# T5 attention values projected feature-major and turned by TensorE transposes, in a vision tower on eight cores

## The chip, the cores and the metric

One Trainium2 chip, all eight cores, one launch. The 16 images are split two to a core, and no core talks to another. The time is the device time of the slowest core in microseconds (us); for the kernel before it is 270.96 us, the median of 3 runs (270.64 to 270.99).

## What is computed

A tokenizer (16 x 16 patches, two layer norms, a class token in front), a linear attention block, a T5 encoder of four layers, a second attention block with 196 stored tokens, and a mixture of experts. Everything is float32. An image has N = 65 tokens, so a core holds T = 130; the width is D = 192. The change lies in the T5 layers:

```python
for i in range(L):                                   # L = 4, H = 12 heads of DK = 64
    nx = t5_layer_norm(h, ln1[i])
    q = (nx @ attn_q[i]).reshape(b, s, H, DK)
    k = (nx @ attn_k[i]).reshape(b, s, H, DK)
    v = (nx @ attn_v[i]).reshape(b, s, H, DK)
    scores = jnp.einsum('bqhd,bkhd->bhqk', q, k) + bias
    attn = jax.nn.softmax(scores, axis=-1)
    ctx = jnp.einsum('bhqk,bkhd->bqhd', attn, v).reshape(b, s, H * DK)
    h = h + ctx @ attn_o[i]
    nx = t5_layer_norm(h, ln2[i])
    y = jax.nn.relu(nx @ ffn_wi[i]) @ ffn_wo[i]      # layers 1 and 3 add 8 gelu experts, top 2
    h = h + y
```

`attn_v[i]` is 192 x 768: it gives 768 value features for each token.

## The kernel before

**Layout.** Activations are stored feature-major: `ug` (the stream times the gain of the norm, not yet divided by the root mean square) is [128 partitions, 2 chunks, 130 tokens]. Chunk 0 has features 0 to 127, chunk 1 has features 128 to 191, stored twice, in partitions 0 to 63 and 64 to 127, so that two products of 64 rows can stand in the array at once. A weight of 192 x 768 has its first 128 rows as 768 columns and the last 64 rows as two halves of 384 columns, one in each half of the partitions.

**Products.** `mm(dst, lhs, rhs, ...)` (L1207) loads `lhs` as the stationary operand and streams `rhs`. A float32 product leaves two records on TensorE, a transpose one. Query and key columns come from `project0` (chunk 0, three products of 128 x 128 weights by 130 tokens) and `project1_both` (chunk 1, both halves, six products of 64 rows in pairs): the weights are stationary, the result is feature-major, three tiles of 128 features to one PSUM bank (`bank[:, b]`).

**Values before.** They are needed token-major (`v`: [65 tokens, image, 768]), so the tokens are stationary: `values0(h, i)` has 65 tokens of `ug` chunk 0 as the stationary operand and 384 weight columns streaming, for half h of the heads and image i; `values1(i)` adds chunk 1 for both halves of the heads at once. The four results stand in banks 4 to 7 (`VBANK`), and ScalarE's `values(u)` copies each to `v`, times the token's inverse root mean square (`rcol`).

**Attention of a layer.** The work is cut into four units u = (half of the heads, image). Each goes through:

- `scores(u)` on PE: 12 products of 64 x 65 by 65, into banks 0 and 1 (u even) or 2 and 3 (u odd).
- `biased(u)` and `largest(u)` on DVE: scale, add the bias, write `P`; the maximum of each head.
- `subtracted(u)` on POOL: `P` less the maximum.
- `exp(u)` on ACT.
- `transposed(u)` on PE: six transposes of 65 x 65 into bank u; then DVE copies them to `PT`.
- `contexts(u)` on PE: sums by a product with ones, and six products with `v`, in bank 4 + u; then ACT's `inverse_sums(u)` and a multiplication on DVE into `cT`.

**Order.** Every engine's program is written out by hand in one order; waits are counts on semaphores. PE: queries and keys, `values0(0, 0)`, scores 0 and 1, `values0(1, 0)`, scores 2, `values0(0, 1)`, scores 3, `values1(0)`, `transposed(0)`, `values0(1, 1)`, `transposed(1)`, `values1(1)`, contexts 0, `transposed(2)`, contexts 1, `transposed(3)`, contexts 2 and 3. `transposed(0)` waits for `exp(0)` and for `biased(2)`, because unit 2's scores stand in the bank that it writes (L1418). DVE: biased and largest of units 0 to 2, the copy of `transposed(0)`, biased and largest of unit 3, the other copies. ACT: exp 0, values, exp 1, values, exp 2, two values, exp 3, then the inverse sums.

**Weights.** SP loads 20 slots of a ring ahead of their use, in the order of `LOADS`; a slot is filled again when the last product with its weight has signalled (`last_use`).

Of the kernel before, what the change touches and what calls it, by code (L numbers as in the profile page):

```python
# [18 lines left out]
ACT = mybir.ActivationFunctionType  # L19
# [4 lines left out]
IMAGES = ALL_IMAGES // CORES  # L24
NP = SIDE * SIDE
N = NP + 1
# [114 lines left out]
def vit_tower(nc, a, out):  # L141
    ctx = ExitStack()
    with ctx:
# [6 lines left out]
        def count(name, per=1, start=0):  # L150
            return Count(sem(name), per, start)
# [166 lines left out]
        k_full, k_ev = count("k_full", 2), count("k_ev", 2)  # L318
        v_full, v_ev = count("v_full", 4), count("v_ev", 4)
# [49 lines left out]
        V_ORDER = (0, 2, 1, 3)  # L369
# [9 lines left out]
        def last_use(k):  # L379
# [29 lines left out]
            c = {"q": q_full, "k": k_full, "v": v_full, "wi": f_up}[name[:-1]]  # L409
# [217 lines left out]
        def _(act):  # L627
# [105 lines left out]
            for layer in range(LAYERS):  # L733
# [8 lines left out]
                def values(u):  # L742
                    h, i = UNITS[u]
                    wait(act, v_full, layer, 2 * i + h + 1)
                    act.activation(v[0:N, i, h * HB * DK:(h + 1) * HB * DK], bank[0:N, VBANK[h][i], 0:HB * DK], ACT.Copy,
                                   scale=rcol[:, i:i + 1]).then_inc(v_ev.sem, 1)

# [5 lines left out]
                for u in range(3):  # L753
                    exp(layer, u)
                    values(V_ORDER[u])
                values(V_ORDER[3])
# [448 lines left out]
        def _(pe):  # L1205
# [217 lines left out]
            def contexts(layer, u):  # L1423
# [3 lines left out]
                wait(pe, v_ev, layer, V_ORDER.index(u) + 1)  # L1427
# [20 lines left out]
            for layer in range(LAYERS):  # L1448
# [20 lines left out]
                def values0(h, i):  # L1469

                    mm(bank[0:N, VBANK[h][i], 0:F // 2], ug[:, 0, i * N:(i + 1) * N], wv[:, h * F // 2:(h + 1) * F // 2],
                       True, False)

                def values1(i):

                    for h in range(2):
                        r = slice(h * D1, (h + 1) * D1)
                        mm(bank[0:N, VBANK[h][i], 0:F // 2], ug[r, 1, i * N:(i + 1) * N], wv[r, F:F + F // 2],
                           False, True).then_inc(v_full.sem, 1)


                values0(0, 0)
# [5 lines left out]
                values0(1, 0)  # L1488
                wait(pe, p_add, layer, 1)
                scores(layer, 2)  # L1490

                wait(pe, n_rs, layer, 1)
                wait(pe, n_rc, layer, 1)
                if layer == 0:
                    wait(pe, l_rs, 1, 1)
                values0(0, 1)
                wait(pe, p_add, layer, 2)
                scores(layer, 3)
                values1(0)
                transposed(layer, 0)  # L1500
                values0(1, 1)
                transposed(layer, 1)
                values1(1)
# [437 lines left out]
```

## Time and profile before

| | us |
|---|---|
| median of 3 runs | 270.96 (270.64 to 270.99) |
| the profiled execution, device time | 270.38 |
| its span, slowest core (core 5) | 268.6 |
| spans of the eight cores | 266.8 to 268.6 |
| PE busy (matmul records) | 255.4 (95%) |
| PE weight loads busy | 216.8 (81%) |
| DVE, ACT, POOL busy | 103.6, 100.9, 52.0 |

The span runs from the first to the last instruction of the program on one core; the device time holds 1.8 us more. Times of the trace are us from the span's start. A row of a timeline merges neighbouring instructions of one form: its start, its length from the first start to the last end, and how many. The ends of products are modelled, and they overlap: what a group takes on PE is read from its start to the start of the next group. In brackets stands how long the engine was idle before the row, and what ended that.

### The profile page before, as it was taken

The numbers are of one execution on the slowest core, as the hardware profiler recorded it, in microseconds if no ns is written. First come the engines' busy times: TensorE is split into PE (matmuls) and PEld (weight loads), VectorE is DVE, ScalarE is ACT, GpSimd is POOL, SyncE is SP. The second block draws the span as 40 slices with busy tenths as digits, with TensorE's granted clock in tenths as the row PEclk, the third lists the DMA queues.
The fourth block names the chain that finished last, engine by engine and source line by source line (L and its number), as shares of the span: only waits on it lengthen the run. The fifth ranks groups of instructions, "written<-read, shape, count | busy, mean of one in ns | idle before, by whom it ended". The sixth has DMA issues, their size and how long they took to land.

```text
span 268.6 us, 7541 instructions; the slowest of 8 cores (266.8 to 268.6 us)
## 1 busy us (share of the span) xinstructions
PE 255.4 (95%) x2842; PEld 216.8 (81%) x2842; DVE 103.6 (39%) x270; ACT 100.9 (38%) x260; POOL 52.0 (19%) x74
## 2 busy tenths in 40 slices
PE   7998999999999999999999999999999898999983
PEld 7987876897688999998488947899999785668973
DVE  2335246434645312011742274433022137673341
ACT  2235037322734232222462246134024046773350
POOL 8000224121310323021311131005134300001100
PEclk9999999999999999999999999999999999999998
DMA  5974999999977399898535863515760000000000
GB/s 139 293 230 110 225 254 260 232 369 320 342 268 232 87 244 252 221 270 254 176 90 165 273 183 91 124 55 115 174 194 0 2 0 4 1 2 2 2 0 17
DMA packets 29586, 42.15 MB, mean 157 GB/s; under 512 B 13840, under 2 KB 21648, under 8 KB 29552
## 3 DMA queue, kind: packets, MB, share of 16 engines
q1 hardware_dynamic: 29408, 41.47, 54.3%
q8 instruction: 24, 0.39, 0.6%
q10 hardware_dynamic: 144, 0.20, 0.2%
q14 instruction: 10, 0.08, 0.1%
HBM read 41.56 MB, written 0.10 MB: 155 GB/s over the span
## 4 chain that ended last, share of the span: by engine, by line
PE 90%; ACT 3%; issue 3%; DVE 2%; POOL 0%; DVEq 0%; ACTq 0%; POOLq 0%
PE bank L1207 84%; PE bank L1420 3%; PE bank L1691 2%; ACT big L848 1%; ACT big L704 0%; ACT big L812 0%; DVE xn L903 0%; ACT kz L691 0%; ACT rstd L634 0%; DVE mx L1130 0%; PE bank L1277 0%; ACT sq L715 0%; ACT rstd L636 0%; DVE uT L966 0%; PE bank L1607 0%
## 5 line engine op out<-in xcount | busy, mean ns | idle before, releaser
L1207 PE MATMUL bank<-big,ring 128*128 128x130 f32 (+1 forms) x644 | 66.2, 280 | 0.8 <-DVE big L1197 0.4
L1207 PEld LDWEIGHTS bank<-big,ring 128*128 128x128 f32 (+1 forms) x644 | 60.0, 170 | 5.5 <-issue 3.4
L1207 PE MATMUL bank<-xn,ring 128*128 128x130 f32 (+1 forms) x384 | 35.7, 279 | 0.8 <-DVE xn L903 0.8
L1207 PEld LDWEIGHTS bank<-xn,ring 128*128 128x128 f32 (+1 forms) x384 | 33.6, 189 | 2.1 <-issue 1.2
L602 POOL TENSOR_TENSOR big<-big 128x390 f32<-128x390 f32 x16 | 17.6, 1116 | 61.3 <-ACT big L786 31.5
L1207 PE MATMUL bank<-ug,ring 128*128 128x130 f32 (+1 forms) x288 | 29.1, 283 | 0.2 <-DVE ug L917 0.2
L1086 DVE TENSOR_TENSOR big<-big 128x390 f32<-128x390 f32 x16 | 12.1, 768 | 42.2 <-ACT big L786 35.4
L1207 PEld LDWEIGHTS bank<-ug,ring 128*128 128x128 f32 (+1 forms) x288 | 25.9, 189 | 2.3 <-issue 1.2
L786 ACT ACTIVATE big<-bank 128x390 f32<-128x390 f32 x32 | 13.7, 501 | 34.9 <-PE bank L1207 34.9
L1207 PE MATMUL bank<-ring,ug 128*65 128x384 f32 (+1 forms) x64 | 20.3, 501 | 0.0
L583 POOL TENSOR_TENSOR big<-big,mx 65x390 f32<-65x390 f32 x16 | 13.3, 834 | 28.2 <-DVE mx L990 28.2
L1207 PE MATMUL bank<-mean_of 128*128 128x128 f32 x98 | 15.9, 319 | 2.3 <-DVE mean_half L865 1.6
L564 POOL TENSOR_SCALAR ug_next<-uT,vec 128x130 f32<-128x130 f32 x14 | 8.4, 615 | 47.8 <-DVE ug L976 42.0
L1207 PEld LDWEIGHTS bank<-mean_of 128*128 128x128 f32 x98 | 14.7, 232 | 2.5 <-issue 2.4
L715 ACT ACTIVATE sq<-uT 128x130 f32<-128x130 f32 x16 | 5.0, 312 | 29.1 <-DVE uT L966 28.8
L1207 PE MATMUL bank<-big,v 128*64 128x65 f32 (+2 forms) x384 | 15.9, 221 | 0.0
L1207 PEld LDWEIGHTS bank<-big,v 128*64 128x64 f32 (+2 forms) x384 | 14.2, 123 | 1.3
L1028 DVE COPY big<-bank 65x390 f32<-65x390 f32 x16 | 8.9, 557 | 10.0 <-PE bank L1420 10.0
L1207 PEld LDWEIGHTS bank<-kz,qT 64*65 64x65 f32 x192 | 6.8, 134 | 7.2 <-issue 7.2
L731 ACT ACTIVATE big<-big 65x390 f32<-65x390 f32 x16 | 8.3, 520 | 11.2 <-POOL big L583 11.2
L1420 PEld LDWEIGHTS bank<-cst,big 65*65 65x65 f32 x96 | 6.9, 138 | 6.2 <-issue 5.7
L1207 PE MATMUL bank<-xc,ring 128*128 128x130 f32 (+2 forms) x112 | 11.3, 282 | 0.4 <-DVE xc L910 0.2
(186 smaller groups left out, 329.2 us busy)
## 6 DMA issues: line engine op xcount, KB each, us to landing
ring<-in_weights SPq DMA_DIRECT2D x50, 576.0 KB, 7.1
ring<-in_weights SPq DMA_DIRECT2D x19, 384.0 KB, 6.0
ring<-in_weights SPq DMA_DIRECT2D x2, 288.0 KB, 6.3
ring<-in_weights SPq DMA_DIRECT2D x4, 128.0 KB, 4.5
ring<-in_weights SPq DMA_DIRECT2D x1, 480.0 KB, 6.8
ring<-in_weights SPq DMA_DIRECT2D x10, 48.0 KB, 3.7
ring<-in_weights SPq DMA_DIRECT2D x7, 64.0 KB, 3.5
ring<-in_weights SPq DMA_DIRECT2D x1, 292.0 KB, 2.7
```

What stands on the lines that cost most here:

```text
L564: pool.tensor_scalar(ug_next[:, c, :], uT[:, c, :], vecs(gain, 2 * layer + c), None, ALU.mult).then_inc(n_next.sem, 1)
L583: return pool.tensor_tensor(p, p, x[:, i, h * HB:(h + 1) * HB].unsqueeze(2).broadcast_to([N, HB, N]), op)
L602: pool.tensor_tensor(x, x, over(cwb[:, e, :], FH), ALU.mult).then_inc(e_mulp.sem, 1)
L715: act.activation(sq[:, c, :], uT[:, c, :], ACT.Square).then_inc(n_sq.sem, 1)
L731: act.activation(P[:, h, i, :], P[:, h, i, :], ACT.Exp).then_inc(p_exp.sem, 1)
L786: act.activation(hid[:, slot(e), s * FH:(s + 1) * FH, :], chunks(bank[:, (0, 4)[e % 2] + s], FH), ACT.Gelu).then_inc(e_act.sem, 1)
L848: act.activation(r2[:, p, 0:n, :], chunks(bank[:, p], n), ACT.Relu).then_inc(r_rel, 1)
L1028: dve.tensor_copy(PT[0:N, h, i, :], bank[0:N, u, 0:HB * N]).then_inc(pt_ev.sem, 1)
L1086: dve.tensor_tensor(x, x, over(cwb[:, e, :], FH), ALU.mult).then_inc(e_muld.sem, 1)
L1207: return pe.matmul(dst, lhs, rhs, start=start, stop=stop)
L1420: last = pe.transpose(bank[0:N, u, k * N:(k + 1) * N], P[:, h, i, k * N:(k + 1) * N], ident[0:N, 0:N])
L1691: last = pe.transpose(bank[0:SCH, transposed_bank(u), k:k + N], bP[:, i, s + x, t * SCH:(t + 1) * SCH], ident[0:N, 0:N])
```

## The change

`values0` and `values1` are gone. The values are projected like queries and keys: `project0(wv, ug, 4, 0)`, `project0(wv, ug, 5, 1)` and `project1_both(wv, ug, 4, vt_full)` leave them feature-major in banks 4 and 5. ACT's new `value_columns(h)` copies each bank to half of `cT` (free until the contexts are written). PE's new `value_rows(h)` transposes three 128 x 65 pieces for each image into the old banks `VBANK`, and `values(u)` reads those as before. The order of PE and of ACT changes with it: scores 2 and 3 and `transposed(0)` now follow the projection without value work between them. All of it happens in each of the four layers.

```diff
--- before.py
+++ after.py
@@ -316,6 +316,7 @@
         g_xn = count("g_xn", 2)
         q_full, q_ev = count("q_full", 2), count("q_ev", 2)
         k_full, k_ev = count("k_full", 2), count("k_ev", 2)
+        vt_full, vt_ev = count("vt_full", 2), count("vt_ev", 2)
         v_full, v_ev = count("v_full", 4), count("v_ev", 4)
         s_full = count("s_full", 4)
         p_add = count("p_add", 4)
@@ -366,7 +367,6 @@
         A_SCORES, A_Y, A_SUMS = (4, 0), (4, 6), (5, 7)
         UNITS = [(h, i) for h in range(2) for i in range(IMAGES)]
         VBANK = ((4, 5), (6, 7))
-        V_ORDER = (0, 2, 1, 3)
         BU = HB * IMAGES
         PAIRS = [(0, g, k) for k in range(2) for g in range(NG)] + [(1, g, k) for g in range(NG) for k in range(2)]
         AHEAD = 3
@@ -406,7 +406,7 @@
                 if e == E - 1:
                     return y_0.sem, y_0.at(OUTS[f"f{name[3]}"], 1)
                 return e_dn.sem, e_dn.at(m, e + 1)
-            c = {"q": q_full, "k": k_full, "v": v_full, "wi": f_up}[name[:-1]]
+            c = {"q": q_full, "k": k_full, "v": vt_full, "wi": f_up}[name[:-1]]
             return c.sem, c.at(int(name[-1]), c.per)
 
         def undivided(u):
@@ -741,19 +741,28 @@
 
                 def values(u):
                     h, i = UNITS[u]
-                    wait(act, v_full, layer, 2 * i + h + 1)
+                    wait(act, v_full, layer, u + 1)
                     act.activation(v[0:N, i, h * HB * DK:(h + 1) * HB * DK], bank[0:N, VBANK[h][i], 0:HB * DK], ACT.Copy,
                                    scale=rcol[:, i:i + 1]).then_inc(v_ev.sem, 1)
+
+                def value_columns(h):
+                    wait(act, vt_full, layer, h + 1)
+                    act.activation(cT[:, h * FH:(h + 1) * FH, :], chunks(bank[:, 4 + h], FH), ACT.Copy).then_inc(vt_ev.sem, 1)
 
                 def inverse_sums(u):
                     wait(act, c_full, layer, u + 1)
                     power_of(cR[:, u, :], bank[:, 4 + u, FH * N:2 * FH * N], -1.0, 0.0, 1.0, c_inv.sem)
 
                 wait(act, n_rc, layer, 1)
-                for u in range(3):
-                    exp(layer, u)
-                    values(V_ORDER[u])
-                values(V_ORDER[3])
+                value_columns(0)
+                exp(layer, 0)
+                value_columns(1)
+                exp(layer, 1)
+                values(0)
+                values(1)
+                exp(layer, 2)
+                values(2)
+                values(3)
                 exp(layer, 3)
                 for u in range(4):
                     inverse_sums(u)
@@ -1424,7 +1433,7 @@
                 h, i = UNITS[u]
 
                 wait(pe, pt_ev, layer, u + 1)
-                wait(pe, v_ev, layer, V_ORDER.index(u) + 1)
+                wait(pe, v_ev, layer, u + 1)
                 p = PT[:, h, i, :]
                 for k in range(2):
                     mm(bank[k * DK:(k + 1) * DK, 4 + u, FH * N:2 * FH * N], ones[:, 0:DK],
@@ -1466,41 +1475,35 @@
                 project1_both(wq, ug, 0, q_full, 2)
                 wv = loaded(pe, f"v{layer}")
 
-                def values0(h, i):
-
-                    mm(bank[0:N, VBANK[h][i], 0:F // 2], ug[:, 0, i * N:(i + 1) * N], wv[:, h * F // 2:(h + 1) * F // 2],
-                       True, False)
-
-                def values1(i):
-
-                    for h in range(2):
-                        r = slice(h * D1, (h + 1) * D1)
-                        mm(bank[0:N, VBANK[h][i], 0:F // 2], ug[r, 1, i * N:(i + 1) * N], wv[r, F:F + F // 2],
-                           False, True).then_inc(v_full.sem, 1)
-
-
-                values0(0, 0)
+                def value_rows(h):
+
+                    for i in range(IMAGES):
+                        for j in range(FH):
+                            last = pe.transpose(bank[0:N, VBANK[h][i], j * 128:(j + 1) * 128], cT[:, h * FH + j, i * N:(i + 1) * N], ident)
+                        last.then_inc(v_full.sem, 1)
+
+                project0(wv, ug, 4, 0)
                 for u in range(2):
 
                     wait(pe, k_ev, layer, u + 1)
                     wait(pe, q_ev, layer, u + 1)
                     scores(layer, u)
-                values0(1, 0)
+                wait(pe, n_rc, layer, 1)
+                project0(wv, ug, 5, 1)
+                project1_both(wv, ug, 4, vt_full)
                 wait(pe, p_add, layer, 1)
                 scores(layer, 2)
+                wait(pe, p_add, layer, 2)
+                scores(layer, 3)
+                transposed(layer, 0)
 
                 wait(pe, n_rs, layer, 1)
-                wait(pe, n_rc, layer, 1)
                 if layer == 0:
                     wait(pe, l_rs, 1, 1)
-                values0(0, 1)
-                wait(pe, p_add, layer, 2)
-                scores(layer, 3)
-                values1(0)
-                transposed(layer, 0)
-                values0(1, 1)
+                wait(pe, vt_ev, layer, 2)
+                value_rows(0)
                 transposed(layer, 1)
-                values1(1)
+                value_rows(1)
                 contexts(layer, 0)
                 transposed(layer, 2)
                 contexts(layer, 1)
```

In the instruction lists below, `kz,qT` are scores, `ring,ug` the old value products, `ug,ring` a projection with stationary weights, and `cst,big` a transpose; a bracket names the semaphores waited for.

PE, layer 0, from scores 2 to the transposes of `P`, before:

```order
L1207 MATMUL bank<-kz,qT 65x65 [waits p_add]
L1207 MATMUL bank<-kz,qT 65x65 x5
L1207 MATMUL bank<-ring,ug 65x384 [waits n_rs,n_rc,l_rs]
L1207 MATMUL bank<-kz,qT 65x65 [waits p_add]
L1207 MATMUL bank<-kz,qT 65x65 x5
L1207 MATMUL bank<-ring,ug 65x384 x2
L1420 MATMUL bank<-cst,big 65x65 [waits p_exp,p_add]
L1420 MATMUL bank<-cst,big 65x65 x5
L1207 MATMUL bank<-ring,ug 65x384
L1420 MATMUL bank<-cst,big 65x65 [waits p_exp,p_add]
```

The same place in the changed kernel:

```order
L1216 MATMUL bank<-ug,ring 128x130 [waits n_rc]
L1216 MATMUL bank<-ug,ring 128x130 x8
L1216 MATMUL bank<-kz,qT 65x65 [waits p_add]
L1216 MATMUL bank<-kz,qT 65x65 x5
L1216 MATMUL bank<-kz,qT 65x65 [waits p_add]
L1216 MATMUL bank<-kz,qT 65x65 x5
L1429 MATMUL bank<-cst,big 65x65 [waits p_exp,p_add]
L1429 MATMUL bank<-cst,big 65x65 x5
L1482 MATMUL bank<-cst,big 65x128 [waits n_rs,l_rs,vt_ev]
L1482 MATMUL bank<-cst,big 65x128 x5
L1429 MATMUL bank<-cst,big 65x65 [waits p_exp,p_add]
L1429 MATMUL bank<-cst,big 65x65 x5
```

The value work that stood around scores 3 and behind `transposed(0)` has moved ahead of scores 2 or become transposes behind `transposed(0)`.

ACT, layer 1, before, from the eviction of the queries on:

```order
L740 ACTIVATE qT<-bank 128x390 [waits q_full] x2
L731 ACTIVATE big<-big 65x390 [waits n_rc,p_sub]
L745 ACTIVATE v<-bank,rcol 65x384 [waits v_full]
L731 ACTIVATE big<-big 65x390 [waits p_sub]
L745 ACTIVATE v<-bank,rcol 65x384 [waits v_full]
L731 ACTIVATE big<-big 65x390 [waits p_sub]
L745 ACTIVATE v<-bank,rcol 65x384 [waits v_full] x2
```

In the changed kernel:

```order
L740 ACTIVATE qT<-bank 128x390 [waits q_full] x2
L750 ACTIVATE big<-bank 128x390 [waits n_rc,vt_full]
L731 ACTIVATE big<-big 65x390 [waits p_sub]
L750 ACTIVATE big<-bank 128x390 [waits vt_full]
L731 ACTIVATE big<-big 65x390 [waits p_sub]
L745 ACTIVATE v<-bank,rcol 65x384 [waits v_full] x2
L731 ACTIVATE big<-big 65x390 [waits p_sub]
```

Two evictions of 128 x 390 stand ahead of `exp(0)` and `exp(1)`, and the copies to `v` come in pairs behind `exp(1)` and `exp(2)`.

## Rows read from the trace of the kernel before

**Rows 1.** the page: span, section 1, and the granted clock of section 2
```profile
span 268.6 us, 7541 instructions; the slowest of 8 cores (266.8 to 268.6 us)
...
PE 255.4 (95%) x2842; PEld 216.8 (81%) x2842; DVE 103.6 (39%) x270; ACT 100.9 (38%) x260; POOL 52.0 (19%) x74
...
PEclk9999999999999999999999999999999999999998
```

**Rows 2.** the page, section 4: the chain that ended last, by engine
```profile
PE 90%; ACT 3%; issue 3%; DVE 2%; POOL 0%; DVEq 0%; ACTq 0%; POOLq 0%
```

**Rows 3.** timeline of PE, layer 1, attention: start us, length us, engine, line, operation
```profile
63.57 0.86 PE L1207 MATMUL bank<-ring,ug 128*65 128x384 f32 x2
64.37 0.96 PE L1207 MATMUL bank<-kz,qT 64*65 64x65 f32 x24
65.26 0.86 PE L1207 MATMUL bank<-ring,ug 128*65 128x384 f32 x2
66.05 0.57 PE L1207 MATMUL bank<-kz,qT 64*65 64x65 f32 x12
66.55 0.86 PE L1207 MATMUL bank<-ring,ug 128*65 128x384 f32 x2
67.34 0.57 PE L1207 MATMUL bank<-kz,qT 64*65 64x65 f32 x12
67.75 0.81 PE L1207 MATMUL bank<-ring,ug 64*65 64x384 f32 x4
68.49 0.57 PE L1420 MATMUL bank<-cst,big 65*65 65x65 f32 x6
68.89 0.81 PE L1207 MATMUL bank<-ring,ug 128*65 128x384 f32 x2
69.89 0.54 PE L1420 MATMUL bank<-cst,big 65*65 65x65 f32 x6 [0.19 <-ACT big L731]
70.36 0.86 PE L1207 MATMUL bank<-ring,ug 64*65 64x384 f32 x4
71.16 0.55 PE L1207 MATMUL bank<-big,ones 128*64 128x195 f32 x4
...
73.31 0.57 PE L1420 MATMUL bank<-cst,big 65*65 65x65 f32 x6
...
74.89 0.55 PE L1207 MATMUL bank<-big,ones 128*64 128x195 f32 x4 [0.18 <-issue]
```

**Rows 4.** timeline of PE, layer 1, the projections just before
```profile
60.52 3.13 PE L1207 MATMUL bank<-ug,ring 128*128 128x130 f32 x36
```

**Rows 5.** timeline of PE, the tokenizer: six transposes of 128 columns
```profile
8.33 0.82 PE L1277 MATMUL bank<-cst,big 128*128 128x128 f32 x6
8.98 0.49 PE L1207 MATMUL bank<-vec,cst 128*128 128x192 f32 x2
```

**Rows 6.** timeline of ACT, layer 1, attention
```profile
63.73 0.88 ACT L740 ACTIVATE qT<-bank 128x390 f32<-128x390 f32 x2 [2.18 <-PE bank L1207]
67.40 0.53 ACT L731 ACTIVATE big<-big 65x390 f32<-65x390 f32 x1 [2.79 <-POOL big L583]
68.65 0.58 ACT L745 ACTIVATE v<-bank,rcol 65x384 f32<-65x384 f32 x1 [0.72 <-PE bank L1207]
69.13 0.51 ACT L731 ACTIVATE big<-big 65x390 f32<-65x390 f32 x1
```

**Rows 7.** timeline of DVE, layer 1, attention
```profile
67.44 0.61 DVE L983 SCALAR_TENSOR_TENSOR big<-bank,rcol,bias 65x390 f32<-65x390 f32 x1
...
69.16 0.56 DVE L1028 COPY big<-bank 65x390 f32<-65x390 f32 x1 [0.45 <-PE bank L1420]
...
73.98 0.56 DVE L1028 COPY big<-bank 65x390 f32<-65x390 f32 x1 [0.77 <-PE bank L1420]
```

**Rows 8.** timeline of POOL, layer 1, attention
```profile
66.48 0.83 POOL L583 TENSOR_TENSOR big<-big,mx 65x390 f32<-65x390 f32 x1 [5.84 <-DVE mx L990]
...
71.06 0.83 POOL L583 TENSOR_TENSOR big<-big,mx 65x390 f32<-65x390 f32 x1 [1.37 <-DVE mx L990]
```

## The prediction

> **What bounds the kernel now.** I read the page first: PE is busy for 95% of the span, and the granted clock is 9 or more tenths in all slices but the last [rows 1]. The chain that ended last runs through PE for 90% of the span, and no DMA is named in it [rows 2]. So PE's own row of work is the bound, and what PE no longer has to issue comes off the time, unless a wait takes its place. I then read PE's timeline of one layer's attention, layer 1 [rows 3]; the other three layers repeat it to within 0.1 us. From the first value product to the last unit's contexts PE idles only twice: 0.19 us before `transposed(1)`, for `exp(1)`, and 0.18 before contexts 3 [rows 3]. Last I read ACT, DVE and POOL over the same stretch [rows 6 to 8], since PE's waits end there.
>
> **What goes.** From start to next start, the value products of a layer take 0.80 (63.57 to 64.37), 0.79 (65.26 to 66.05), 0.79 (66.55 to 67.34), 0.74 (67.75 to 68.49), 1.00 (68.89 to 69.89, with the idle 0.19) and 0.80 (70.36 to 71.16): 4.92 us [rows 3].
>
> **What comes on PE.** The 36 records of 130 columns before the attention (12 of full height, 24 that run in pairs, so 24 steps) take 63.57 - 60.52 = 3.05 us [rows 3, 4]. A change of the product's shape costs something: 12 scores behind which such a change stands take 0.50 (66.05 to 66.55), and 12 without it 0.41 (67.34 to 67.75) [rows 3]. I take 0.09 for leaving a shape and 0.09 for the first weights of the next; with two of each in the 3.05 us a step is (3.05 - 0.36) / 24 = 0.112. The new projection is 6 + 6 full records and 6 pairs:
> - first half, between the query projection and scores: 6 x 0.112 + 0.18 = 0.85;
> - second half, behind scores 1: 0.85;
> - chunk 1, in pairs, directly ahead of scores: 6 x 0.112 + 0.09 = 0.77.
>
> The twelve transposes stream 128 columns of the identity and leave one record each. Six such in the tokenizer take 8.98 - 8.33 = 0.65 us, 0.109 each [rows 5]. Those have 128 stationary columns, the new ones 65, which I don't expect to be dearer; so 2 x 0.65, and 0.09 for the change of shape ahead of the contexts: 1.40. Together 0.85 + 0.85 + 0.77 + 1.40 = 3.87 in place of 4.92. Scores 2 and 3 now stand together, and the two transposes of `P` stand among transposes, which also avoids changes: 24 scores take 1.69 in place of 0.89 + 0.50 + 0.41 = 1.80 for all four, and `transposed(0)` and `(1)` 0.73 in place of 0.40 + 0.47 = 0.87 [rows 3]. So 1.05 + 0.11 + 0.14 = 1.30 us a layer go, the old idle of 0.19 among them: before any new wait.
>
> **The transposes: a rule against.** The row says 0.109 us for each transpose in a row of them. The Trainium skill ("TensorE: Matmul & The Clock Gate", Part 4: PE-mode transpose) gives about 275 ns for a 128 x 128 transpose in a kernel's context, in bf16. Taken twelve times, that would be 3.3 us a layer in place of 1.3, an estimate from that page, and the change would lose time. The trace disagrees where transposes stand in a row [rows 5], and I stay with the row.
>
> **The wait that comes.** With the work in its new place, on the clock of layer 1: first half 63.57 to 64.42, scores 0 and 1 to 65.31, second half to 66.15, chunk 1 to 66.93, scores 2 and 3 to 67.73. Now `transposed(0)` needs two things.
> - `biased(2)` on DVE. Before, scores 2 had long ended, and it began at 67.44 when DVE came free [rows 7]. Now scores 2 end late: PE passes them at 67.28, their last results and the signal are some 0.25 later (`values(0)` on ACT began at 68.65, 0.16 after PE had gone on to the next shape [rows 3, 6]). So 67.54 + 0.61 = 68.15.
> - `exp(0)` on ACT. POOL gives its operand at 66.48 + 0.83 = 67.31 [rows 8], 0.05 later now; but `value_columns(0)` stands ahead in ACT's queue. It begins when chunk 1 is complete, about 67.18, and takes ACT for 0.44 (the two evictions of 128 x 390 take 0.88 [rows 6]); then `exp(0)`, 67.62 to 68.15.
>
> So both come at 68.15. PE starts 0.25 after such an end (`exp(1)` ended at 69.64, PE began at 69.89 [rows 3, 6]), or 0.35 (the last copy of DVE ended at 74.54, contexts 3 began at 74.89 [rows 3, 7]); between, 68.45. **PE idles for 0.72 us a layer** where it idled 0.19 before.
>
> From there: `transposed(0)` 68.45 to 68.83; `value_rows(0)` to 69.48 (`value_columns(1)` ended at about 68.5: no wait); `transposed(1)` to 69.84 (`exp(1)` ends at 69.15, plus 0.25: just hidden); `value_rows(1)` and the change of shape to 70.59. Contexts 0, 71.16 before, start at 70.59: **0.57 us earlier**. ACT's `values(0)` follows the first transposes, 69.42 to 69.98, in time.
>
> What is late next: `transposed(3)` needs `exp(3)`, and that needs `biased(3)`, which stands behind the copy of `transposed(0)` on DVE. The copy starts at about 69.09 in place of 69.16 [rows 7], so this chain has gained only 0.07: POOL's last subtraction, 71.06 to 71.89 [rows 8], moves to 71.82, and `exp(3)`, now free of values ahead of it, runs from 71.91 to 72.43; with 0.25 PE can begin at 72.68. PE arrives at 73.31 - 0.56 = 72.75 [rows 3]. It fits, by 0.07. Behind it nothing changes: contexts 3 hang on `transposed(3)` and its copy, 74.89 - 73.31 = 1.58 later [rows 3], and the output projection hangs on contexts 3.
>
> ACT has two evictions more a layer, 0.88 us, in all four layers 3.5. They cost nothing beyond the wait counted above as long as ACT's row (67.18 to 72.43) has the gaps that it waits for POOL in; its sum there is 2 x 0.44 + 4 x 0.42 + 4 x 0.47 = 4.4 of 5.25 us, by the starts of [rows 6]. If that cover goes, exp 3 is late and PE waits. SP refills a value slot some 4 us earlier; nobody waits for a load [rows 2], so I count nothing.
>
> **Sum.** By prices 1.30 - 0.72 = 0.58 a layer, by the walk 0.57, rounded down to 0.56 for its roundings: 0.56 x 4 = 2.25 us. The profiled execution of 270.38 would become 268.1. The median of the runs shown lies 0.58 above that execution, so 270.96 - 2.25 = **268.7 us**.
>
> **Bounds of what the trace doesn't show.** The idle before `transposed(0)`: with a release after 0.15 and DVE free at once it is 0.5, and the gain 0.8 a layer, 3.2 in all; no less idle than that, since the two ends at 68.15 don't move. At the other end ACT's and DVE's steps each come 0.1 to 0.15 later than I drew them, the 0.07 before `transposed(3)` turns into a wait of 0.4, and the gain is 0.15 a layer, 0.6 in all.
>
> **Rivals.**
> 1. *The waits eat it.* For it: two covers of only 0.07 us, and ACT loaded to 84% in the stretch. Against: the copies that DVE makes are no later than before. Gain 0 to 0.13 a layer: 270.4 to 271.0. Chance 0.13.
> 2. *Hardly a wait.* If PE idled no more than the 0.19 of before, 4 x (1.30 - 0.19) = 4.4 us would go: 266.5. For it: the walk stands on estimates of shape changes. Against: `biased(2)` cannot start before scores 2 have ended, and PE waits for it by a semaphore. Chance 0.07.
> 3. *Slower: the transposes don't overlap.* A transpose's own record lasts 0.82 - 5 x 0.109 = 0.27 us [rows 5]. If the new ones, with 65 stationary columns and a moving identity, followed each other only at their ends, twelve would take 3.3 in place of 1.3: 2.0 - 0.56 = 1.4 a layer worse, 276.7. The point from which it decides is 0.109 + 0.56 / 12 = 0.156 us each. For it: nothing here shows a transpose with 65 stationary and 128 moving columns; against: [rows 5]. Chance 0.06. The page of the Trainium skill named above would give this case.
> 4. *Slower through ACT's order.* `value_columns(0)` ahead of `exp(0)` waits for PE's last projection. If its results came 0.7 later than I take, every step behind would slip by as much, and 0.15 a layer would be lost: 271.6. Chance 0.04.
>
> **Numbers.** The forecast, a gain of 0.6 to 3.2 us, has the remaining 0.70. What a measurement can tell from no change is 0.2%, 0.54 us. Faster by more: 0.70 + 0.07 = 0.77. Within it: rival 1, 0.13. Slower: 0.06 + 0.04 = 0.10. The range holds 8 in 10: the forecast's own bounds (267.8 to 270.4), a little of rival 2 below and the better half of rival 1 above: 267.6 to 270.6.
>
> **What would show it.** Right: in each layer six transposes of 65 x 128 in 0.65 us; one idle of 0.6 to 0.8 us before `transposed(0)`, ended by DVE's `biased(2)` or ACT's `exp(0)`; contexts 0 about 7.0 us after the first value projection in place of 7.6; contexts 3 about 10.75 in place of 11.3. Wrong: transposes over 0.16 us each; a second idle over 0.2 us before `transposed(1)`, contexts 0 or `transposed(3)`; or a time between other stages that moves by over 0.3 us a layer.

## The result and the profile after

The changed kernel takes 268.81 us (median of 20 runs), the kernel before, run beside it on the same chip, 271.25. The medians are of all runs; the ratio leaves out one run of each kernel that took over 300 us. It is 0.9917, 95% interval 0.9898 to 0.9936. Times 270.96 us that is 268.7 us: 2.25 us less, with an interval of 1.7 to 2.8. The profiled execution took 270.33 us, no less than the one before; why, the last part of this section shows.

The page, its span, section 1 and section 4 (the chain that ended last, by engine), to be held against [rows 1, 2]:

```profile
span 268.5 us, 7721 instructions; the slowest of 8 cores (264.8 to 268.5 us)
...
PE 253.1 (94%) x2922; PEld 226.7 (84%) x2922; DVE 103.8 (39%) x270; ACT 104.0 (39%) x268; POOL 52.1 (19%) x74
...
PE 78%; SPq 7%; DVE 5%; issue 4%; ACT 2%; DMA 2%; DVEq 0%; POOL 0%; ACTq 0%; POOLq 0%
```

PE has 2.3 us less of busy time, ACT 3.1 more (eight evictions), and DVE's share of the chain has risen from 2% to 5%: the chain now leaves PE for DVE once a layer. (The shares of SPq and DMA belong to loads of weights in the first 26 us, ahead of the layers, and not to the change in them.) PE's timeline of layer 1 (core 4; columns as in [rows 3]) shows where:

```profile
61.65 3.99 PE L1216 MATMUL bank<-ug,ring 128*128 128x130 f32 x42
65.58 0.93 PE L1216 MATMUL bank<-kz,qT 64*65 64x65 f32 x24
66.43 1.81 PE L1216 MATMUL bank<-ug,ring 128*128 128x130 f32 x18
68.07 0.87 PE L1216 MATMUL bank<-kz,qT 64*65 64x65 f32 x24
69.49 0.54 PE L1429 MATMUL bank<-cst,big 65*65 65x65 f32 x6 [0.55 <-DVE big L992]
69.87 0.82 PE L1482 MATMUL bank<-cst,big 128*65 128x128 f32 x6
70.64 0.54 PE L1429 MATMUL bank<-cst,big 65*65 65x65 f32 x6
...
71.76 0.55 PE L1216 MATMUL bank<-big,ones 128*64 128x195 f32 x4
...
73.92 0.57 PE L1429 MATMUL bank<-cst,big 65*65 65x65 f32 x6
...
75.41 0.55 PE L1216 MATMUL bank<-big,ones 128*64 128x195 f32 x4
```

The first row holds queries, keys (36 records, 3.05 us as in [rows 3, 4]) and the first value half, which so starts at 64.70. Contexts 0 follow 7.06 us after it (before: 7.59), contexts 3 10.71 (11.32). One idle of 0.55 us stands before `transposed(0)`, ended by DVE. From the first projection of a layer to contexts 3 it is 75.41 - 61.65 = 13.76 us, where it was 74.89 - 60.52 = 14.37 [rows 3, 4]: 0.61 less. **This length is the layer measure used below**; the shortest over all layers and cores is 14.28 before and 13.70 after (the same difference of starts, taken in each), 0.58 less, and four layers make 2.3 us. The medians over all layers and cores are 14.29 and 13.72, so the shortest stands for most of them; but the changed kernel's layers spread more (13.70 to 13.90, and one of 14.32) than those before (14.28 to 14.38).

DVE and ACT over the same stretch, to be held against [rows 6, 7]:

```profile
67.46 0.61 DVE L992 SCALAR_TENSOR_TENSOR big<-bank,rcol,bias 65x390 f32<-65x390 f32 x1
...
68.71 0.62 DVE L992 SCALAR_TENSOR_TENSOR big<-bank,rcol,bias 65x390 f32<-65x390 f32 x1
```

```profile
68.33 0.50 ACT L750 ACTIVATE big<-bank 128x390 f32<-128x390 f32 x1 [2.58 <-PE bank L1216]
68.72 0.52 ACT L731 ACTIVATE big<-big 65x390 f32<-65x390 f32 x1
...
69.80 0.53 ACT L731 ACTIVATE big<-big 65x390 f32<-65x390 f32 x1 [0.18 <-POOL big L583]
...
72.96 0.53 ACT L731 ACTIVATE big<-big 65x390 f32<-65x390 f32 x1
```

`biased(2)` ends at 69.33, `exp(0)` at 68.72 + 0.52 = 69.24: DVE is last by 0.09 us, and PE goes on 0.16 after it. The late scores are only a small part of this wait: `biased(1)` and `biased(2)` start 68.71 - 67.46 = 1.25 apart, and before, where DVE was never short of scores there, 67.44 - 66.25 = 1.19 [rows 7]; the row of `biased(1)` in the kernel before is

```profile
66.25 0.61 DVE L983 SCALAR_TENSOR_TENSOR big<-bank,rcol,bias 65x390 f32<-65x390 f32 x1
```

So DVE's own row of work for units 0 and 1 would have let `biased(2)` start no more than 0.06 earlier. `exp(1)` ends at 70.33, and `transposed(1)` starts 0.31 later: it looks hidden, since no idle is printed, but experiments 2 and 4 show otherwise.

**Why this profiled execution gained nothing.** Two things beside the change lengthen its slowest core, core 4. The first is an idle that no wait explains, in layer 0's feed-forward products (PE, core 4):

```profile
51.48 0.91 PE L1216 MATMUL bank<-ug,ring 128*128 128x130 f32 x6
53.85 1.70 PE L1216 MATMUL bank<-ug,ring 128*128 128x130 f32 x18 [1.47 <-issue]
```

Core 2 has one of 0.92 us at the same place. The second is TensorE's clock: from 259.32 to 262.74 core 4 was granted 0.50 of full speed, its lower level of 1.2 GHz, in the middle of a row of products with no idle before the fall but the 0.36 us at its start, which core 5 has as well. The window (length, busy us of PE, PEld, DVE, ACT and POOL, granted clock, DMA share, GB/s), then the same 46 products on core 4 and on core 5, whose clock did not fall:

```profile
259.32:262.74 3.42, 3.42 (x18) 3.19 (x19) 1.02 (x3) 0.00 (x0) 0.00 (x0) 0.50 0.00 0
```

```profile
258.74 6.09 PE L1216 MATMUL bank<-big,ring 128*128 128x130 f32 x46 [0.36 <-DVE big L1206]
```

```profile
256.61 4.51 PE L1216 MATMUL bank<-big,ring 128*128 128x130 f32 x46 [0.35 <-DVE big L1206]
```

They take 6.09 - 4.51 = 1.58 us longer. Spans, by core:

```profile
core 4: 268.5 us, clock 0.994
core 5: 264.8 us, clock 0.999
```

Less 1.47 and 1.58 us, core 4 would stand at 265.4, among the others (264.8 to 266.5). The fastest core went from 266.8 to 264.8 us, 2.0 less. Why the clock fell there the trace does not show. Some core has a mean clock of 0.993 or 0.994 in 13 of the 19 runs that the ratio counts, so such a stretch may well be common.

### The profile page after: what moved, and what is told of

Its sections match the earlier page's. It is cut to its first block, busy times and chain, and to the rows that moved or that the text cites. A ratio compares the mean times of both kernels' runs of the same rounds, so it can differ in the third digit from the quotient of the medians.

```text
span 268.5 us, 7721 instructions; the slowest of 8 cores (264.8 to 268.5 us)
## 1 busy us (share of the span) xinstructions
PE 253.1 (94%) x2922; PEld 226.7 (84%) x2922; DVE 103.8 (39%) x270; ACT 104.0 (39%) x268; POOL 52.1 (19%) x74
## 4 chain that ended last, share of the span: by engine, by line
PE 78%; SPq 7%; DVE 5%; issue 4%; ACT 2%; DMA 2%; DVEq 0%; POOL 0%; ACTq 0%; POOLq 0%
PE bank L1216 70%; SPq L505 6%; PE bank L1429 3%; DVE big L992 3%; PE bank L1694 2%; PE bank L1482 2%; DMA ring<-in_weights 2%; DVE mx L999 1%; ACT big L857 1%; ACT big L821 0%; DVE xn L912 0%; ACT kz L691 0%; ACT rstd L634 0%; DVE mx L1139 0%; ACT sq L715 0%
## 5 line engine op out<-in xcount | busy, mean ns | idle before, releaser
L1216 PE MATMUL bank<-big,ring 128*128 128x130 f32 (+1 forms) x644 | 67.7, 283 | 0.5 <-DVE big L1206 0.4
L1216 PEld LDWEIGHTS bank<-big,ring 128*128 128x128 f32 (+1 forms) x644 | 61.4, 173 | 5.2 <-issue 3.2
L1216 PE MATMUL bank<-ug,ring 128*128 128x130 f32 (+1 forms) x384 | 40.0, 285 | 1.7 <-issue 1.5
L1216 PEld LDWEIGHTS bank<-ug,ring 128*128 128x128 f32 (+1 forms) x384 | 34.9, 189 | 5.1 <-issue 2.8
L1216 PE MATMUL bank<-big,ones 128*64 128x195 f32 (+3 forms) x104 | 10.9, 320 | 0.4
L992 DVE SCALAR_TENSOR_TENSOR big<-bank,rcol,bias 65x390 f32<-65x390 f32 x16 | 9.8, 615 | 3.7 <-PE bank L1216 3.7
L1216 PEld LDWEIGHTS bank<-xc,ring 128*128 128x128 f32 (+2 forms) x112 | 10.0, 181 | 1.4 <-issue 0.8
L1429 PE MATMUL bank<-cst,big 65*65 65x65 f32 x96 | 8.8, 228 | 2.3 <-DVE big L992 2.2
```

The lines of the kernel that those rows point to most:

```text
L992: dve.scalar_tensor_tensor(P[:, h, i, :].rearrange("p (k x) -> p k x", k=2), bank[0:N, 2 * (u % 2):2 * (u % 2) + 2, 0:FH * N], rcol[:, i:i ...
L1216: return pe.matmul(dst, lhs, rhs, start=start, stop=stop)
L1429: last = pe.transpose(bank[0:N, u, k * N:(k + 1) * N], P[:, h, i, k * N:(k + 1) * N], ident[0:N, 0:N])
```

## The experiments

All ratios are to the kernel before, run beside each on the same chip. "Layer" is the layer measure, the shortest over layers and cores; the changed kernel's is 13.70.

**1. The changed kernel once more**, as a base for the next three.

> The changed kernel itself, beside which the others of this call are read. Both theories: 2.0 to 2.6 us less than the kernel before; one idle of about 0.55 us a layer before transposed(0).

Measured: 0.9922 (0.9899 to 0.9945), 269.77 us; layer 13.70. On core 3, PE, layer 1:

```profile
71.64 0.52 PE L1216 MATMUL bank<-big,v 128*64 128x65 f32 x12
72.25 0.54 PE L1429 MATMUL bank<-cst,big 65*65 65x65 f32 x6
```

Contexts take 0.45 from start to start elsewhere (73.47 to 73.92 above), here 0.61: on this core `transposed(3)` comes 0.16 late. No idle is printed, since the modelled end of the row ahead covers it. What it waits for is open. `exp(3)` (ACT, core 3) is the only condition that ends near it:

```profile
71.13 0.53 ACT L731 ACTIVATE big<-big 65x390 f32<-65x390 f32 x1
```

But it ended at 71.66, 0.59 ahead, where `exp(1)` releases PE after 0.25 to 0.31. The lateness still has to do with it: `transposed(3)` comes over 0.05 late in 8 of the 32 layers of the changed kernel's profile, and in 1 of 32 in experiment 12, where `exp(3)` ends some 0.2 us earlier.

**2. The value transposes issued twice.** Each layer has 12 redundant transposes, each pair with the same result.

```diff
-                        for j in range(FH):
+                        for j in (*range(FH), *range(FH)):
                             last = pe.transpose(
```

> value_rows issues each of its transposes twice (the same result, written twice): 12 transposes more a layer. Theory (TensorE is the bound behind transposed(0), and a 65 x 128 transpose in a row costs 0.109 us): 12 x 0.109 = 1.31 us a layer, 5.2 us over the changed kernel, within 0.8. Rival (ScalarE's and VectorE's chain to exp 3 is the bound there, TensorE follows it): under 2.5 us. Second rival (a transpose costs the 0.27 us that its record lasts): 13 us.

Measured: 1.0112 (1.0084 to 1.0139), 274.84 us, 5.1 above experiment 1; layer 14.93. PE, core 3:

```profile
69.15 1.48 PE L1482 MATMUL bank<-cst,big 128*65 128x128 f32 x12
70.46 0.52 PE L1429 MATMUL bank<-cst,big 65*65 65x65 f32 x6
```

Twelve take 1.31 us, 0.109 each. So the transposes overlap and are priced right. But six took 0.77 in the changed kernel (69.87 to 70.64): if they cost 0.65, the other 0.12 was the wait for `exp(1)`. Over all its layers and cores they took 0.66 to 0.77, mostly 0.70 to 0.73.

**3 and 4. Filler in the idle, and the same filler behind it.** Two fillers, products of constants into bank 7 that nobody reads, about 0.5 us: once ahead of `transposed(0)`, once behind it.

```diff
                 scores(layer, 3)
-                transposed(layer, 0)
                 wait(pe, n_rs, layer, 1)
                 if layer == 0:
                     wait(pe, l_rs, 1, 1)
+                keep_warm(2, 7)
+                transposed(layer, 0)
```

> Two products of 128 x 128 (four records, 4 x 0.112 + 0.09 = 0.54 us by the rows) that nothing uses, between scores 3 and transposed(0), in each layer. Theory (TensorE idles there for 0.55 us of a gap of some 0.6, waiting for biased(2)): they cost nothing, 0 to 0.3 us over the changed kernel in all. Rival (the idle is an artefact of the modelled ends, TensorE's work is the bound there too): 4 x 0.5 = 2 us over it.

Measured: 0.9935 (0.991 to 0.996), 269.85 us; layer 13.70. PE, core 3:

```profile
68.65 0.87 PE L1216 MATMUL bank<-kz,qT 64*65 64x65 f32 x24
69.46 0.71 PE L1216 MATMUL bank<-mean_of 128*128 128x128 f32 x4
70.07 0.54 PE L1429 MATMUL bank<-cst,big 65*65 65x65 f32 x6
```

`transposed(0)` starts 1.42 us after scores 2, as without filler. The idle is real and holds half a microsecond of work.

```diff
                 transposed(layer, 0)
                 ...
+                keep_warm(2, 7)
                 wait(pe, vt_ev, layer, 2)
```

> The same two products behind transposed(0), in each layer. Theory (from transposed(0) on TensorE's work is the bound again): 4 x 0.45 = 1.8 us over the changed kernel, within 0.4. Rival (the chain over biased(3), the last subtraction and exp 3 to transposed(3) is the bound, with 0.2 us or less of slack on TensorE's side): it hides some of it, under 1.0 us.

Measured: 0.9972 (0.9955 to 0.999), 271.09 us; layer 14.12, 0.42 more. By the ratios it costs 0.5%, 1.4 us. PE, core 3:

```profile
67.89 0.54 PE L1429 MATMUL bank<-cst,big 65*65 65x65 f32 x6 [0.55 <-DVE big L992]
68.77 0.82 PE L1482 MATMUL bank<-cst,big 128*65 128x128 f32 x6
69.42 0.52 PE L1429 MATMUL bank<-cst,big 65*65 65x65 f32 x6
```

The filler takes 0.50 (0.88 where 0.38 stood), and six value transposes now take 0.65. That confirms the reading of experiment 2: the changed kernel has a second, unprinted wait before `transposed(1)`, and the filler hides that much of itself in it: 0.12 in the layer shown for experiment 2, 0.05 to 0.08 in most others, which fits a layer that grew by 0.42 for 0.50 of filler.

**5. `exp(0)` ahead of `value_columns(0)` on ACT.** This asks who sets the idle.

```diff
-                value_columns(0)
                 exp(layer, 0)
+                value_columns(0)
                 value_columns(1)
```

> The changed kernel with ScalarE's exp(0) ahead of value_columns(0). Theory (the new wait before transposed(0) is for VectorE's biased(2), whose end is the last to come): the same idle, within 0.3 us of the changed kernel, 2.3 us under the kernel before. Rival (it is ScalarE's queue, the eviction ahead of exp(0)): the idle falls by some 0.2 us a layer and the time by 0.8 us.

Measured: 0.9936 (0.9917 to 0.9955), 269.32 us; layer 13.83, 0.13 more. PE, core 3:

```profile
67.22 0.54 PE L1429 MATMUL bank<-cst,big 65*65 65x65 f32 x6 [0.53 <-DVE big L992]
67.81 0.84 PE L1482 MATMUL bank<-cst,big 128*65 128x128 f32 x6
```

The idle stays (0.53 for 0.55), so in this order DVE holds it alone; the value transposes start 0.59 instead of 0.38 after `transposed(0)`, since the evictions that they read now stand behind `exp(0)`.

**6. `transposed(0)` into bank 7**, so that it needs no scores to be read first; only the transposes into bank 7 wait for its copy.

```diff
-                wait(pe, p_add, layer, 3 + u // 2)
+                if u:
+                    wait(pe, p_add, layer, 3 + u // 2)
...
-                    last = pe.transpose(bank[0:N, u, ...
+                    last = pe.transpose(bank[0:N, u or 7, ...
...
+                        if h and i:
+                            wait(pe, pt_ev, layer, 1)
```

> transposed(0) writes bank 7 in place of bank 0, so that it needs exp(0) alone and not biased(2); the last transposes of value_rows(1), which write bank 7, wait for its copy. ScalarE's order is that of the changed kernel. Theory (biased(2) came last, exp(0) 0.09 us ahead of it): transposed(0) starts 0.05 to 0.1 us earlier, 0.1 to 0.4 us less in all. Rival (the shared bank is the whole of the idle): the idle is gone, 2 us less.

Measured: 0.9926 (0.9905 to 0.9947), 268.73 us; layer 13.70: no gain that the runs can tell. PE, core 3:

```profile
69.57 0.54 PE L1430 MATMUL bank<-cst,big 65*65 65x65 f32 x6 [0.43 <-ACT big L731]
69.95 0.84 PE L1485 MATMUL bank<-cst,big 128*65 128x128 f32 x6
70.77 0.54 PE L1430 MATMUL bank<-cst,big 65*65 65x65 f32 x6
```

The idle shrinks by 0.12, and the six transposes behind it take 0.82 instead of 0.77: PE arrives earlier and waits longer for `exp(1)`, which waits for POOL. The rest of the 0.12 isn't seen at the layer's end either.

**7. Both, 5 and 6.**

> Both edits: transposed(0) into bank 7, and exp(0) ahead of value_columns(0). Theory (two conditions end at almost the same time, so only lifting both moves the start; then the subtraction of unit 0 on GpSimd is the bound of exp(0)): transposed(0) starts 0.2 us earlier than in the changed kernel, 0.4 to 0.9 us less in all, some 3 us under the kernel before. Rival (value_columns, now later, hold up value_rows(0)): no change or slower.

Measured: 0.9933 (0.9918 to 0.9949), 269.1 us; layer 13.83. The start came as the theory had it, 1.22 us after scores 2 in place of 1.42, but the gain that it expected from this did not come; the rival's case did, for the reason that it gave. PE, core 3:

```profile
68.25 0.54 PE L1430 MATMUL bank<-cst,big 65*65 65x65 f32 x6 [0.34 <-ACT big L731]
69.01 0.84 PE L1485 MATMUL bank<-cst,big 128*65 128x128 f32 x6 [0.22 <-ACT big L750]
```

One wait on ACT became two. ACT has three pieces to deliver (two evictions, one exp) before PE is through `value_rows(0)`, and their order only chooses which is late.

**8. The old products in nearly the new order.** The kernel before, with scores 2 joined to scores 3 and `values0(0, 1)` to `values0(1, 0)`: does the order by itself bring something?

```diff
                 values0(1, 0)
-                wait(pe, p_add, layer, 1)
-                scores(layer, 2)
                 ...
                 values0(0, 1)
+                wait(pe, p_add, layer, 1)
+                scores(layer, 2)
                 wait(pe, p_add, layer, 2)
                 scores(layer, 3)
```

> The kernel before with its old value products, and only scores 2 moved behind values0(0, 1), next to scores 3, as in the change. Theory (the gain comes from the work that the projection saves; the order alone saves one pair of shape changes and adds a wait): 0 to 0.8 us under the kernel before. Rival (the gain is the order's): 1.5 us or more under it.

Measured: 0.9956 (0.994 to 0.9972), 269.94 us beside 271.08: 1.2 us less, more than I expected. PE, core 0, layer 1:

```profile
65.05 1.50 PE L1207 MATMUL bank<-ring,ug 128*65 128x384 f32 x4
66.49 0.93 PE L1207 MATMUL bank<-kz,qT 64*65 64x65 f32 x24
67.25 0.82 PE L1207 MATMUL bank<-ring,ug 64*65 64x384 f32 x4
67.99 0.57 PE L1420 MATMUL bank<-cst,big 65*65 65x65 f32 x6
```

Two value products take 1.44 where they took 0.79 + 0.79, and scores 2 and 3 take 0.76 where they took 0.50 + 0.41 [rows 3]: each join saves some 0.15, the layer is 14.00 for 14.28. No new wait comes before `transposed(0)`, because `values1(0)` still stands between scores 3 and `transposed(0)` and fills the time in which DVE works. About half of the changed kernel's gain (0.44% of 0.83%; 0.28 of 0.58 us a layer) can so be had without its transposes. This does not say that half of the changed kernel's own gain comes from joins: its order pays for them with the new wait.

**9. Value transposes first.** The second half of the projection goes to bank 6, so `value_rows(0)` can stand ahead of `transposed(0)`, in the idle, and `value_rows(1)` ahead of `transposed(1)`.

```diff
-                wait(pe, n_rc, layer, 1)
-                project0(wv, ug, 5, 1)
-                project1_both(wv, ug, 4, vt_full)
+                project0(wv, ug, 6, 1)
+                project1_both(wv, ug, 4, vt_full, 2)
...
                 scores(layer, 3)
+                wait(pe, n_rc, layer, 1)
+                wait(pe, vt_ev, layer, 1)
+                value_rows(0)
                 transposed(layer, 0)
                 ...
-                value_rows(0)
+                value_rows(1)
                 transposed(layer, 1)
-                value_rows(1)
```

> The value columns of the second half stand in bank 6 in place of 5, so that value_rows(0) needs value_columns(0) alone and can run ahead of transposed(0), in the idle time; value_rows(1) runs between transposed(0) and transposed(1). VectorE's order is that of the change. Theory (the idle of 0.55 us is the wait for biased(2) and holds work; but transposed(0) ends 0.15 us later, and the chain over its copy, biased(3), the last subtraction and exp 3 then holds transposed(3) back): contexts 0 come 0.4 to 0.5 us earlier, transposed(3) waits 0.3 us or more, and 0 to 0.8 us less than the changed kernel in all. Rival (no such chain): 1.8 us less than it.

Measured: 0.9873 (0.9846 to 0.9899), 268.78 us beside 272.15; layer 13.69, as in the changed kernel. PE, core 0:

```profile
66.57 0.84 PE L1482 MATMUL bank<-cst,big 128*65 128x128 f32 x6
67.25 0.52 PE L1429 MATMUL bank<-cst,big 65*65 65x65 f32 x6
...
70.35 0.55 PE L1216 MATMUL bank<-big,ones 128*64 128x195 f32 x4 [0.24 <-ACT v L745]
...
71.48 0.54 PE L1429 MATMUL bank<-cst,big 65*65 65x65 f32 x6 [0.23 <-ACT big L731]
```

The idle is filled, and comes back as two others: contexts 1 wait for `values`, `transposed(3)` for `exp(3)`. The ratio is lower than the layer explains: the median is 1.0 us below experiment 1's on the same chip (268.78 and 269.77, each beside a kernel before of 272.15 and 272.00), and the two intervals just touch, at 0.9899. Some of that is in layers other than the shortest: at full clock this version's average 13.69 (13.68 to 13.75), the changed kernel's 13.74 to 13.77 in two profiles, which makes 0.2 to 0.3 us in four layers. The rest is open. The longest spans of the two profiles don't help (266.9 and 269.0): core 0 of experiment 1's had half the clock from 25.20 to 32.02 us.

**10. The same, with `biased(3)` ahead of the copy of `transposed(0)` on DVE.** That copy held `biased(3)`, and with it POOL and `exp(3)`.

```diff
                     largest(layer, u)
+                biased(layer, 3)
                 transposed(0)
-                biased(layer, 3)
                 largest(layer, 3)
```

> As the run before it, and VectorE does biased(3) ahead of the copy of transposed(0). Theory: exp 3 comes some 0.5 us earlier relative to that run, transposed(3) no longer waits, and each layer takes 0.4 to 0.5 us less than in the changed kernel: 1.5 to 2.0 us less than it, 3.8 to 4.4 us less than the kernel before. Rival (TensorE's idle cannot be used, since everything behind transposed(0) is bound by it): no change.

Measured: 0.9839 (0.981 to 0.9868), 267.92 us; layer 13.24, 0.46 below the changed kernel. PE, core 0:

```profile
65.16 0.87 PE L1216 MATMUL bank<-kz,qT 64*65 64x65 f32 x24
66.06 0.84 PE L1482 MATMUL bank<-cst,big 128*65 128x128 f32 x6
...
68.33 0.55 PE L1216 MATMUL bank<-big,ones 128*64 128x195 f32 x4
```

From scores 2 to contexts 0 it takes 3.17 us (3.69 in the changed kernel), and no idle is printed between, though unprinted waits are left (scores 2 and 3 take 0.90 to the transposes, 0.81 in experiment 3). It is the best version found and beats both kernels; times 270.96 it is 266.6 us (265.8 to 267.4).

**11. Loads paced** (on the changed kernel): SP issues a load only when the third-last has landed. The theory was that full DMA queues make the unexplained idle.

```diff
+                if k >= 3:
+                    sp.wait_ge(s_w[(k - 3) % RING], ARRIVED[LOADS[k - 3]])
                 if k >= RING:
```

> The changed kernel with at most three weight loads in flight: SP waits for the landing of the third-last before it issues one. Nothing else moves. Theory (the idle of 0.4 to 1.7 us that single cores show in layer 0 behind the sixth record of the first projection of the feed-forward part, with nothing waited for, is TensorE's own code, whose 16 KB transfer queues behind the weights): no core shows it, the spans of the cores lie closer together, and the time of the slowest is 0.3 to 1.5 us less than the changed kernel's. Rival (it has nothing to do with the weights' traffic): the same idle on one or two cores, and the same time.

Measured: 1.0097 (1.0071 to 1.0123), 274.88 us: slower, not faster. PE, core 0:

```profile
29.88 2.05 PE L1218 MATMUL bank<-mean_of 128*128 128x128 f32 x8 [4.38 <-DMA ring<-in_weights]
```

Weights of the early stages arrive late: all cores wait at this place, for 2.3 to 4.4 us. The granted clock falls to 0.50 during that idle and stays there while PE works on:

```profile
26.82:33.65 6.83, 3.77 (x17) 3.81 (x18) 0.29 (x1) 0.00 (x0) 0.00 (x0) 0.50 0.68 145
```

So core 0 pays 4.38 us of waiting and about 1.9 more (an estimate: half of the 3.77 us in which PE was busy at half clock). Core 2 still showed the unexplained idle, 1.05 us long. Both the theory and its rival fell on the time; on the idle the rival's "the same on one or two cores" held. Pacing costs, and doesn't test the theory cleanly.

**12. Experiment 10's DVE order alone, on the changed kernel.**

> The changed kernel with VectorE's biased(3) ahead of the copy of transposed(0), and nothing else: the half of the edit of e10 that e9 left out. Theory (e10 gained because the work moved into the idle time, and VectorE's order only kept exp 3 from holding it back): alone it changes nothing, within 0.3 us of the changed kernel. Rival (the order on VectorE is what gained): 1.5 us or more less than it.

Measured: 0.9925 (0.9903 to 0.9946), 268.58 us; layer 13.70. No change: the DVE order is worth its 0.46 us a layer only once the transposes have been moved. Nor do the moved transposes alone shorten the shortest layer (experiment 9, 13.69), though they may bring something in time.

## Why the prediction held, point by point

On layer 1's clock of [rows 3], 1.13 us earlier than core 4's above:

| | predicted | measured |
|---|---|---|
| first half to scores 2 | 3.36 | 68.07 - 64.70 = 3.37 |
| scores 2 to `transposed(0)` | 1.52 | 69.49 - 68.07 = 1.42 |
| idle in it | 0.72 | 1.42 - 0.80 = 0.62 (printed 0.55) |
| `transposed(0)` to contexts 0 | 2.14 | 71.76 - 69.49 = 2.27 |
| contexts 0 earlier | 0.57 | 7.59 - 7.06 = 0.53 |
| contexts 3 after first half | 10.75 | 10.71 |
| gain a layer | 0.56 | 0.58 to 0.61 |
| in all | 2.25 | 2.25 (1.7 to 2.8) |

- **The prices of the new work held.** (In brackets what was predicted.) Forty-two records take 3.93, so the first half 0.88 (0.85); second half and chunk 1 together 1.64 (1.62); six transposes 0.65 (0.65), shown by experiments 2 and 4.
- **The rule against did not come true here.** The row said 0.109 us a transpose, and the new ones measured 1.31 / 12 = 0.109 (experiment 2). The Trainium skill ("TensorE: Matmul & The Clock Gate", Part 4: PE-mode transpose) gives about 275 ns for a 128 x 128 transpose in bf16, in one kernel's context. These are float32 and 65 x 128; no run here of transposes in a row agrees, and the measurement decides. A single record's 0.27 us (0.82 - 5 x 0.109) is near that figure, but it is how long one is under way, not what each adds. Rival 3 fell with it.
- **The wait came, mis-sized in two ways that nearly cancelled.** Both partners were drawn right: moved by 1.13, the prediction has `biased(2)` and `exp(0)` end at 69.28; they ended at 69.33 and 69.24. It put the start of `biased(2)` down to the late end of scores 2; DVE's own row would have held it to within 0.06 of the same time. But PE was released 0.16 after DVE, not 0.25 to 0.35 after, so the idle was 0.10 shorter. And "just hidden" failed for `exp(1)`: the start at 70.64 has a wait of 0.12 in it. Half of that is the release by ACT, 0.31 here where 0.25 was taken (0.25 in 21 of the profile's 32 layers, where the wait is 0.05 to 0.08 as a rule). The other half is that `transposed(0)` came 0.09 earlier than drawn and `exp(1)` 0.05 later. That the walk's end was right to 0.04 us is luck: two misses of about 0.1 with opposite signs. So is the exact 2.25, in an interval of 1.7 to 2.8.
- **The cover of 0.07 before `transposed(3)`** was too thin to rest on. On core 4 `exp(3)` ended at 73.49, 0.43 before `transposed(3)` started; in a quarter of the layers `transposed(3)` came late, by up to 0.16 as a rule (experiment 1). "Behind it nothing changes" missed by 0.08 as well: contexts 3 came 1.49 after `transposed(3)`, not 1.58, for [rows 3]'s idle of 0.18 before contexts 3 is not there.
- **The joins.** The prediction takes 0.80 for scores 2 and 3 together, 0.11 less than apart. With experiment 3's filler behind them, in the changed kernel, they take 69.46 - 68.65 = 0.81; in experiment 8, with other work around them, 0.76, which saves 0.15, and as much is saved by joining two value products. The prediction did not ask what the order alone would bring to the old products; it is about half of what the changed kernel gains.
- **Not foreseen:** the idle on single cores and a stretch at half clock, below. Together they hid the gain in the one profiled execution.

## What to carry to other kernels

A wait that a change creates need not stand alone: here four steps (bank reads on DVE, evictions and exps on ACT, POOL's subtraction) were all within 0.2 us of each other, and taking the first away (experiments 5 to 7) only showed the next. Move work into the idle and mend the next engine's order in the same edit (the shortest layer fell by 0.01, 0.46 and 0 us in experiments 9, 10 and 12), and before crediting a new algorithm, run the old one in the new order (experiment 8). To learn whether a wait is real, put filler in it and then behind it: a row without a printed idle can still hold one. And before a profiled span is explained by the change, read the granted clock and the idles of that core outside the changed stretch: here they were worth more than the change.

## What the runs showed of the hardware

- **Waits hidden by modelled ends.** Six transposes took 0.65, 0.70, 0.77 and 0.82 us in different kernels, and no idle was printed for the excess of up to 0.17. Starts, not printed idles, tell it.
- **Releases differ by engine.** PE started 0.16 to 0.17 us after DVE's `biased(2)` had ended in nearly all layers, and 0.25 or 0.31 after ACT's `exp(1)`.
- **The granted clock falls on single cores.** Half clock: core 4 of the changed kernel's profile from 259.32 to 262.74, core 0 of experiment 1's from 25.20 to 32.02, all cores of experiment 11 for 3.4 or 6.8 us from 26.8 to 28.9 on, each time around a wait of 2.3 to 4.4 us for a weight. A mean of 0.81 on cores 4 to 7 of experiment 1, for 6 to 9 us at about 38 and 59 to 65 us: layers 0 and 1 take 14.36 to 14.83 there, against 13.70 to 13.89. The shortest layer as a measure is free of this; the time of the slowest core is not.
- **An idle without a wait, on single cores.** In layer 0's feed-forward products, behind the sixth record: 1.47 and 0.92 us on two cores of the changed kernel's profile, 0.91 and 0.50 on two cores of experiment 1's. DMA traffic of core 4 from 51 to 52 us, by queue (packets, MB, share of 16 engines):

```profile
q1 hardware_dynamic: 68, 0.28, 100.0%
q8 instruction: 1, 0.02, 8.1%
```

A transfer of 16 KB of instruction code ended there at 52.40, beside weight loads that kept the queues full, and the product behind the idle started 1.45 later, at 53.85. This repeats. The place is fixed: counted from TensorE's first product, it is the 567th record in every kernel, also in experiments 3 and 4, where four records of filler ahead of it move it from behind the sixth record to behind the second. In the profiles of all fourteen runs, 112 cores, this record comes 0.37 to 2.05 us after the one ahead on 24 cores, and on all 24 the last 16 KB of code had landed 1.27 to 1.72 us before it. On the other 88 it comes 0.11 to 0.15 after, and the code had landed 1.34 us before or earlier. The kernel before shows it once, small (0.43 on core 4): TensorE comes to that record at 53.9 to 54.7 us there, in the changed kernel, where no idle holds it, at about 52, so the faster kernel meets its own code sooner. That TensorE waits here for code that comes late is therefore well supported; it is not shown, since no run moves the code alone. Pacing the loads did not remove it (experiment 11: landed at 57.34, the product at 58.81). What makes the transfer late is open.
